# Issuing half of each expert group's row loads from ScalarE's queue in a mixture-of-experts kernel

**Trace summary.** One profiled execution on the slowest core, in us unless ns is written; L12 is line 12 of the kernel. 1 busy time (PEld: TensorE's weight loads), 2 busy tenths in 40 slices (PEclk: granted clock), 3 DMA queues, 4 the chain that ended last, 5 costly groups with the idle time before them and its releaser, 6 DMA issues.

```text
span 475.0 us, 10569 instructions
## 1 busy us (share of the span) xinstructions
PE 375.2 (79%) x3207; PEld 280.6 (59%) x3207; DVE 369.0 (78%) x1056; ACT 203.1 (43%) x532; POOL 312.3 (66%) x442
## 2 busy tenths in 40 slices
PE   8899999999999999999999988656897657560000
PEld 4668678787778787777777766423675436340000
DVE  3878999999999999999999985582665567770546
ACT  2224454454444454454454543312685656540000
POOL 6345646888867888858888877653577777777000
PEclk9999999999999999999999998867999997975555
DMA  7996001231111111111112001026787665520897
GB/s 235 342 214 187 24 13 46 64 118 54 46 46 36 55 47 56 35 47 47 46 45 68 35 23 58 33 80 204 231 263 223 185 188 167 157 74 12 321 415 324
DMA packets 31319, 57.77 MB, mean 122 GB/s; under 512 B 6524, under 2 KB 22286, under 8 KB 30765
## 3 DMA queue, kind: packets, MB, share of 16 engines
q1 hardware_dynamic: 22816, 34.99, 25.3%
q0 software_dynamic: 7296, 17.92, 10.5%
q10 hardware_dynamic: 1152, 4.19, 2.2%
HBM read 34.85 MB, written 25.64 MB: 127 GB/s over the span
## 4 chain that ended last, share of the span: by engine, by line
PE 46%; DVE 19%; SPq 11%; issue 10%; DMA 9%; POOL 2%; ACT 1%; DVEq 0%; POOLq 0%; ACTq 0%
PE bank L1187 16%; SPq L401 8%; PE bank L1127 6%; PE bank L1071 5%; DMA xc_or_xin<-expert_outputs 5%; PE E L1098 5%; DVE gmax L745 3%; DVE gsum L794 3%; PE bank L1050 3%; DMA xc_or_xin<-slot_rows 2%; PE bank L1160 2%; POOL expert_outputs L571 2%; PE bank L1168 2%; PE bank L1256 2%; PE bank L1147 1%
## 5 line engine op out<-in xcount | busy, mean ns | idle before, releaser
L1187 PE MATMUL bank<-vT,prob 128*128 128x256 f32 x512 | 119.3, 386 | 0.5 <-POOL prob L506 0.5
L1187 PEld LDWEIGHTS bank<-vT,prob 128*128 128x128 f32 x512 | 95.8, 192 | 13.4 <-POOL prob L506 1.3
L571 POOL DMA_INDIRECT expert_outputs<-vT,dest x80 | 78.8, 985 | 32.7 <-issue 18.6
L506 POOL TENSOR_TENSOR prob<-prob,ginv 128x1024 f32<-128x1024 f32 x32 | 61.1, 1911 | 26.9 <-DVE ginv L809 26.9
L485 POOL DMA_INDIRECT slot_rows<-rows,slot x64 | 68.5, 1070 | 12.5 <-issue 11.8
L794 DVE TENSOR_REDUCE gsum<-prob 128x32 f32<-128x1024 f32 x32 | 38.5, 1204 | 3.9 <-ACT prob L628 3.6
L745 DVE TENSOR_REDUCE gmax<-E 128x32 f32<-128x1024 f32 x32 | 39.0, 1219 | 2.8 <-PE E L1098 2.5
L1227 PE MATMUL E<-ident,xc_or_xin 128*128 128x128 f32 x160 | 26.2, 316 | 18.4 <-DMA xc_or_xin<-slot_rows 18.4
L1012 DVE COPY rows<-values_s 64x256 f32 x112 | 34.6, 331 | 7.7 <-issue 6.7
L628 ACT ACTIVATE prob<-prob 128x1024 f32<-128x1024 f32 x32 | 33.8, 1056 | 14.9 <-DVE prob L749 14.9
L749 DVE TENSOR_TENSOR prob<-E,gmax 128x1024 f32<-128x1024 f32 x32 | 39.2, 1224 | 1.1
(11 more groups left out here) (198 smaller groups left out, 825.7 us busy)
## 6 DMA issues: line engine op xcount, KB each, us to landing
xc_or_xin<-slot_rows SPq DMA_DIRECT2D x48, 129.0 KB
xc_or_xin<-slot_rows SPq DMA_DIRECT2D x64, 64.5 KB
xt<-x_tok SPq DMA_DIRECT2D x32, 128.0 KB, 2.1
values_s<-values SPq DMA_DIRECT2D x2, 2048.0 KB, 27.1
vT<-expert_outputs SPq DMA_DIRECT2D x8, 512.0 KB, 9.3
xc_or_xin<-expert_outputs SPq DMA_DIRECT2D x8, 512.0 KB, 11.4
out<-t ACTq DMA_DIRECT2D x8, 512.0 KB, 6.7
xc_or_xin<-x_cm SPq DMA_DIRECT2D x3, 1024.0 KB, 8.9
```

Of the source, the lines that this page charges most:

```text
L506: g.tensor_tensor(prob[:, t % 2], prob[:, t % 2], ginv[:, t % 2].unsqueeze(2).to_broadcast([P, WT * KB, W]), ALU.mult).then_inc(prob_done, 1)
L571: g.indirect_dma_start(out=pair_d, out_offset=bass.IndirectOffsetOnAxis(ap=dest[:, n % NB, k:k + 1], axis=0), in_=yb[:, n % NB, k, :], in_ ...
L1187: mm = m.matmul(av_p, pr[:, j, :], vT[:, b % 2, j, :], start=(j == 0), stop=(j == KB - 1))
```

**Old kernel.**

| what | value |
|---|---|
| median of 3 (lowest to highest) | 476.79 us (475.27 to 478.07) |
| profiled execution: time, span | 476.69 us, 475.0 us |
| busy over the span: PE, DVE, ACT, POOL | 375.2, 369.0, 203.1, 312.3 us |
| busy in 330.5 to 363 us: PE, DVE, ACT, POOL | 27.18, 18.54, 22.43, 21.04 us |
| busy in 376 to 389 us: PE, DVE, ACT, POOL | 9.21, 7.43, 7.55, 9.95 us |
| DMA engines' busy share in the same two stretches | 0.81, 0.62 |
| last load of rows issued at | 413.5 us |
| chain after the last send begins (437.46 us) until the span's end | 37.5 us |

**Task.**

```python
x = conv_attention(x)                    # q, k, v projections, softmax over w, gamma * out + x
t = tokens(x)                            # 4 x 1024 tokens of 256
t = t + banded_mix(layer_norm(t))        # W1, W2, bias
xt = layer_norm(t)                       # the expert layer, 32 experts, 2 for each token:
sel = sigmoid(xt @ expert_sel.T)
sel_val, sel_idx = top_k(sel, 2)
w = zeros((T, E)).at[arange(T)[:, None], sel_idx].add(sel_val)
h = relu(einsum('td,edh->teh', xt, keys))            # d 256, h 64
out = einsum('teh,te,ehv->tv', h, w, values)
t = t + out
```

**Patch.** From group 3 on, SyncE loads only tiles 0 and 1 of a group. ScalarE's queue loads tiles 2 and 3, with registers that it loads itself, and with the same waits on the buffer. In ScalarE's program the loads for group n+3 come at the end of iteration n, behind `transposed(n + 2)`; those of groups 3 and 4 come behind `weighted(0)` and `weighted(1)`. The semaphore that tells that a group's rows are there counts both engines' loads. ScalarE also waits for all scattered rows before its first copy of keys.

```diff
+BY_ACT = 2
 ...
             def load_group(n):
-                start = loaded(sp, starts, entries(1, n), NE * CAP)
+                tiles_here = GROUP if n < NB - 1 else GROUP - BY_ACT
+                start = loaded(sp, starts[:2 * tiles_here], entries(1, n)[:, 0:2 * tiles_here], NE * CAP)
 ...
-                for k in range(GROUP):
+                for k in range(tiles_here):
 ...
+            starts = [act.alloc_register(f"act_start{k}") for k in range(2 * BY_ACT)]
+
+            def load_rest(n):
+                start = loaded(act, starts, entries(1, n)[:, 2 * (GROUP - BY_ACT):2 * GROUP], NE * CAP)
+                if n >= NB:
+                    act.wait_ge(T_mm, 2 * (n - NB) + 2)
+                    act.wait_ge(cols_out, 2 * (n - NB) + 2)
+                if n == NO_PAD_GROUPS:
+                    act.wait_ge(pads_done, 16 * (PB + PR))
+                for i in range(BY_ACT):
+                    k = GROUP - BY_ACT + i
+                    if parts(n) == 1:
+                        act.dma_start(xin[:, n % NB, k, :], slots_d[bass.ds(start[2 * i], P), :]).then_inc(ld_rows[n % NB], 16)
+                    else:
+                        for r in range(2):
+                            act.dma_start(xin[r * HALF:(r + 1) * HALF, n % NB, k, :],
+                                          slots_d[bass.ds(start[2 * i + r], HALF), :]).then_inc(ld_rows[n % NB], 16)
+
             act.wait_ge(sched_out, 1)
             act.wait_ge(ld_keys, 48)
+            for i in range(RB):
+                act.wait_ge(scattered[i], 2 * 16 * len(range(i, NT, RB)))
             keys_copied(0)
             transposed(0)
             for n in range(EARLY):
                 keys_copied(n + 1)
                 transposed(n + 1)
                 weighted(n)
+                load_rest(n + NB - 1)
             transposed(EARLY + 1)
             for n in range(EARLY, GROUPS):
 ...
                     weighted(n - 1)
                 if n + 2 < GROUPS:
                     transposed(n + 2)
+                if n + NB - 1 < GROUPS:
+                    load_rest(n + NB - 1)
             weighted(GROUPS - 1)
```

**Effect.** The kernel now needs 3.6% more time.

The changed kernel takes 494.0 us (median; 491.15 to 499.9) against 477.09 us of the kernel before on the same chip: the ratio is 1.036, with a 95% interval of 1.0323 to 1.0397. It is slower by 17 us, where 516 us had been predicted. The profiled execution's span is 493.4 us, 18.4 us more than before.

The account below looks back on a forecast made before the run. GpSimd's sends bound the kernel before; after the change, each expert group was to cost a full turnaround. The 476.8 us before, plus 42 for the later last load, less 3 for GpSimd's backlog, gave about 516 us, range 499 to 531.

Parts of the forecast that it names:

- GpSimd's sends bound the stage, and load issues made denser by sharing them shorten nothing: Expert stage: GpSimd's 80 gapless sends, one every 1.29 us, about 103 us; SyncE's load issues run ahead of them.
- The lead shrinks to one group: ScalarE's program: loads of group n+3 behind group n+2's transpose copies cut the lead from four groups to one.
- The size of a turn: Full turnaround per expert group: 7.3 us with whole tiles, 8.3 with half tiles, against 5.16 for four sends.
- The register load before the issue: Start of a half-tile turn on ScalarE: 0.94 us from register load until the first issue.
- The last issue: End of ScalarE's four issues in a half-tile turn: 0.47 us, with landing of 2.33 us added after it.
- The transposes were taken at 1.97 us: TensorE's part of a half-tile turn: 1.97 us, since the engine has idled before the transposes.
- Two issues of whole tiles: ScalarE's issues in a whole-tile turn: 2.1 us for the two.
- Landing: Wait for loaded rows in a turn: 2.33 us with half tiles, between 2.33 and 3.81 with whole tiles.
- 42 us of delay: Last load issued near 455 us instead of 413.5, after 7 turns at 7.3 and 8 at 8.3 us, 117 us.
- GpSimd's backlog is gone at the last load, which gives back 3 us: End of the sends: GpSimd has no backlog left by the last load, giving back some 3 us after it.
- The combine behind the sends is unchanged: After GpSimd's last send: the combine of about 35 us stays as before.

**Why the kernel became slower, and less so than predicted.**

**The main cause.** ScalarE's program issued its share of group n+3's row loads behind its copies of group n+2's transposes. Those transposes need group n+2's rows, half of which ScalarE had itself issued one iteration before. So issue, landing, transposes and copies of each group ran one after another. With the load call moved ahead of the copies and all else of the change kept, the kernel took 479.1 us (ratio 1.005 to the kernel before), against 494.0 us. With no load on ScalarE, but SyncE made to wait at the same point, it took 492.4 us. With ScalarE's issues kept as small transfers that nothing waits for, and SyncE loading everything as before, it took 478.7 us. So the short lead is the main cause, and the work in ScalarE's queue by itself costs at most 1%.

Where the time went shows in TensorE's transposes. From group 4 to group 12, with whole tiles, they took 31.5 us before and 42.7 in the changed kernel; with the short lead alone it was 43.0, with the issue work alone 33.3. From group 12 to group 19, with half tiles, it was 43.5 before and 48.4 in the changed kernel; 47.2 with the short lead alone, 44.3 with the issue work alone. In the half-tile groups ScalarE's queue thus has some part: once ScalarE had waited for the transposes, its four issues, a register load, the key copies and the outputs took about as long as the landing and the next transposes, and in four of seven turns the chain of work that ended last went through them. How these 4.9 us divide between the two was not tried further.

**GpSimd's sends bound the stage, and load issues made denser by sharing them shorten nothing: right.** Before, 80 sends started every 1.29 us without a gap. With the loads shared and issued one group earlier, the time was 477.4 us, ratio 1.0039, so sharing gained nothing. The Trainium skill says in "DMA: Bandwidth & Descriptors", section "Issuing engines are not separate DMA queues", that starting DMAs from several engines saves only the sequencer's time to start them. The traces agree: the saved issues of SyncE, 0.47 us each for half a tile, shortened nothing: from the first to the last of GpSimd's 80 sends there were 104.1 us with these shared loads, against 101.9 before.

**The lead shrinks to one group: right.** The prediction held that half of each group's loads would be issued one turn ahead of their use and no longer up to four groups ahead. The transposes of groups 4 to 19 came at the pace of the turns, and SyncE, which held the other half of the loads, now waited 41.7 us in 14 waits for the column copies of earlier groups, where it had waited 2.0 us before. The Trainium skill's advice in "DMA: Bandwidth & Descriptors", section "Rules for kernel authors", to issue a DMA early and wait for it late, is what the load call moved ahead of the copies bears out, with 15 us.

**The size of a turn: wrong, and this is the step that failed.** The prediction took 7.3 us for a whole-tile group and 8.3 for a half-tile one. Measured were 5.3 (343.05 to 385.78 us, eight groups) and 6.9 (385.78 to 434.13 us, seven groups). Over 15 turns that is 91 us in place of 117, which put the time at 516 us where 494.0 was measured. A turn was added up from issue, landing, transposes and copy, with these terms wrong:

- The register load before the issue, 0.94 us, was added to the path. ScalarE's sequencer does it while the copies still run: in one whole-tile turn the register load ran from 359.83 to 360.14 us under copies that ended at 360.48, and the first issue began at 360.51.
- The last issue, 0.47 us, was counted twice. A landing in the chain of the profile is counted from the start of its issue (both stand at 413.50 us before the change), so its 2.33 us hold that issue already.
- The transposes were taken at 1.97 us, the row of one group before which TensorE had been idle for 3.35 us. In the changed kernel ten of the sixteen groups took 1.09 us. Idle time alone does not make them slow: the group at 427.62 us followed 3.70 us of idle time and took 1.09.
- Two issues of whole tiles were priced 0.67 us apart, as half tiles; in the same turn they were 0.51 us apart.

Landing was sized about right: near 2.7 us was taken for whole tiles, that turn had 2.50, and the landings on the changed kernel's chain lie between 2.4 and 3.2. That turn as a whole had 0.51 us between the issues, 2.50 of landing and 1.78 from the start of the transposes to the end of the copies, 4.8 us together. In half-tile turns the path was not always the supposed one either: in four of seven the landing was not on it, as said above.

The slowest turn, from 406.31 to 414.45 us, took 8.1 us, with transposes of 1.97 and a landing of 3.17. The prediction priced every half-tile turn like that one. Its 42 us of delay less 26 would have been 16; the last load of rows was in fact issued 18.2 us later and the last transposes began 18.3 us later.

**GpSimd's backlog is gone at the last load, which gives back 3 us: wrong, but small.** The backlog was as large as before. When the last transposes began, 63 of the 80 sends had started before the change and 64 after it, because in TensorE's program the outputs of a group stand behind the transposes of the group two further on, so that late transposes hold back the sends too. From the issue of the last load to the last send there were 24.0 us before and 23.9 after. So the last transposes came 18.3 us later and the span grew by 18.4 us.

**The combine behind the sends is unchanged: right,** 37.9 us from the last send's start to the end, against 37.5.

**What to carry to other kernels.**

When a load is moved to an engine that also consumes the loaded data, its place in that engine's program decides how far ahead it runs: put the issue ahead of any wait that depends on the previous load, or one group earlier, and a full turnaround leaves the path. A ring of four buffers is no lead of four if the issue stands behind a wait of the last group. To price such a loop, lay out one turn from several turns' rows and not from the slowest of each kind, leave out what a sequencer does under a running instruction, and check from which moment a landing is counted.

**What the runs showed of the hardware.**

- The time that ScalarE's queue takes for an issue did not go by the bytes. Transfers of 16 bytes a row took 342 ns (128 rows) and 502 ns (64 rows) in the median; those of 1032 bytes a row took 339 and 492 ns. Two half tiles thus cost about 1.0 us of queue time where one whole tile costs 0.34, and SyncE shows the same step (0.33 and 0.47 us).
- ScalarE's queue issued a DMA before an instruction that stands ahead of it had begun on the engine. In the changed kernel the two copies of the transposes started at 422.25 and 422.73 us, and the DMA issue, which comes after both in the program, started at 422.52 us.
